# VectorE's main loop written out in a line, in a four-layer attention kernel

**Trace summary.** The page is one execution under the profiler, slowest core; times in us unless marked ns, Lnnn a source line. Parts: engine busy times, 40 slices in busy tenths (PEclk is TensorE's granted clock), DMA queues, the critical chain, the costliest instruction groups (busy, mean ns, idle before and its releaser), DMA issues.

```text
span 4594.3 us, 127885 instructions
## 1 busy us (share of the span) xinstructions
PE 4326.0 (94%) x38309; PEld 3617.0 (79%) x38309; DVE 3785.2 (82%) x10020; ACT 2755.3 (60%) x5761; POOL 2121.7 (46%) x2084
## 2 busy tenths in 40 slices
PE   1899999999999999999999999999999999999859
PEld 1678888888888888888888888888888888888745
DVE  2688888888888888888888888888888888888734
ACT  0466666666666666666666666666666666666522
POOL 0244444445544544444455445544544454455425
PEclk9899999999999999999999999999999999999979
DMA  3001000000000000000000000010000000000036
GB/s 96 17 20 30 19 27 27 29 17 29 27 29 17 27 29 20 26 27 29 17 29 27 29 17 29 27 29 17 27 29 19 28 27 29 17 29 25 19 83 262
DMA packets 127391, 156.21 MB, mean 34 GB/s; under 512 B 23925, under 2 KB 114362, under 8 KB 122618
## 3 DMA queue, kind: packets, MB, share of 16 engines
q1 hardware_dynamic: 127034, 152.93, 10.8%
HBM read 115.01 MB, written 37.88 MB: 33 GB/s over the span
## 4 chain that ended last, share of the span: by engine, by line
PE 82%; issue 6%; DVE 6%; POOL 1%; DMA 1%; DVEq 1%; ACT 1%; SPq 0%; ACTq 0%; POOLq 0%
PE bank L611 17%; PE bank L619 12%; PE bank L681 12%; PE bank L603 8%; PE bank L651 7%; PE bank L711 4%; PE bank L792 4%; PE bank L724 4%; PE bank L706 3%; PE bank L841 2%; PE bank L630 2%; DVE mx L1072 2%; DVE prob L1083 1%; PE bank L1459 1%; PE bank L1467 1%
## 5 line engine op out<-in xcount | busy, mean ns | idle before, releaser
L928 ACT ACTIVATE prob<-prob 128x512 f32<-128x512 f32 x1280 | 781.7, 635 | 656.7 <-DVE prob L1083 655.8
L1072 DVE TENSOR_REDUCE mx<-bank 128x4 f32<-128x512 f32 x1280 | 843.1, 680 | 74.8 <-PE bank L651 66.3
L1336 POOL TENSOR_TENSOR rs_ln<-ve_ln,half 128x2 f32<-128x2 f32 x320 | 226.0, 706 | 1428.8 <-DVE ve_ln L1051 1428.7
L1083 DVE TENSOR_TENSOR prob<-bank,mx 128x512 f32<-128x512 f32 x1280 | 850.0, 681 | 26.1 <-PE bank L681 7.6
L918 ACT ACTIVATE turned<-bank 128x512 f32<-128x512 f32 x960 | 546.5, 597 | 522.4 <-PE bank L603 400.9
L938 ACT ACTIVATE probT<-bank 128x512 f32<-128x512 f32 x1280 | 722.7, 601 | 175.7 <-PE bank L681 161.4
L681 PE MATMUL bank<-ident,prob 128*128 128x128 f32 x5120 | 760.9, 287 | 13.1 <-ACT prob L928 8.7
L681 PEld LDWEIGHTS bank<-ident,prob 128*128 128x128 f32 x5120 | 609.2, 148 | 108.1 <-issue 46.3
L611 PE MATMUL bank<-turned,shared 128*128 128x256 f32 x2560 | 614.7, 383 | 2.0 <-ACT turned L918 1.9
L611 PEld LDWEIGHTS bank<-turned,shared 128*128 128x128 f32 x2560 | 467.8, 191 | 78.3 <-issue 22.9
L1383 POOL TENSOR_SCALAR shared<-turned,half_of 128x512 f32<-128x512 f32 x256 | 399.4, 1570 | 138.6 <-ACT turned L918 138.6
(11 more groups left out here) (215 smaller groups left out, 8291.0 us busy)
## 6 DMA issues: line engine op xcount, KB each, us to landing
shared<-in_x SPq DMA_DIRECT2D x128, 256.0 KB, 3.8
CB<-in_ctx SPq DMA_DIRECT2D x64, 256.0 KB, 3.5
CC<-in_ctx SPq DMA_DIRECT2D x64, 256.0 KB, 2.7
mod<-mod_rows SPq DMA_DIRECT2D x64, 256.0 KB, 3.4
residual<-X SPq DMA_DIRECT2D x64, 256.0 KB, 3.6
out<-turned SPq DMA_DIRECT2D x16, 1024.0 KB, 4.8
turned<-residual SPq DMA_DIRECT2D x14, 1024.0 KB, 6.8
shared<-in_ctxb SPq DMA_DIRECT2D x2, 2048.0 KB, 7.4
```

The lines of the kernel that those rows point to most:

```text
L928: nc.scalar.activation(flat(t), flat(t), ACT.Exp, scale=SCALE[p]).then_inc(*st["act"].mark(f"exp.{b}{r}"))
L1072: nc.vector.tensor_reduce(m[:], banks.of(f"{att}.tile.{b}{r}")[:, :].rearrange("p (h t) -> p h t", h=4), AX, ALU.max)\
L1083: nc.vector.tensor_tensor(t[:], banks.of(f"{att}.tile.{b}{r}")[:, :].rearrange("p (h t) -> p h t", h=4), maxes.of(f"{att}.max.{b}{r}")[:]. ...
```

**Starting point.**

| | us |
|---|---|
| median of 3 runs | 4619.35 |
| lowest, highest | 4616.46, 4643.11 |
| the profiled execution's own time | 4596.14 |
| its span | 4594.3 |
| TensorE busy, matmuls | 4326.0 (94%) |
| VectorE busy | 3785.2 (82%) |
| ScalarE busy | 2755.3 (60%) |
| GpSimd busy | 2121.7 (46%) |
| chain that ended last: TensorE, issue, VectorE | 82%, 6%, 6% |

**Computes.**

```python
# layer 0 (twice: causal on itself, then on the context), 16 heads of 16
energy = jnp.einsum('bhsk,bhtk->bhst', Q, K)
lengths = jnp.sum(energy[:, :, 0, :] != 0, axis=-1)
energy = jnp.where(cols >= lengths[:, :, None, None], -jnp.inf, energy)
score = softmax(energy / sqrt(dk)); out = einsum(score, V) * m
x = layernorm(x + out)                      # ... then a feed-forward part and a third layernorm
# layer 1: two single-head attentions with three layernorms and a gated projection
# layer 2: context = softmax(x @ ctx.T) @ ctx; x = x + context
# layer 3: 8 heads of 32, residual, layernorm, U = (xn @ W_in.T + b_in) @ Bmat,
def step(s, u_t):
    s = silu(s @ A.T) + u_t                 # a scan over the 128 tokens
    return (s, s)
# x = residual + states @ Cmat + mod
```

**Modification.** Only VectorE's call of `drive` comes out otherwise: with `row >= NG` the first part writes out all 64 iterations with integer group numbers, so VectorE has no loop, no branch and no loop register, and each of its waits compares with a constant. `first` is 64 for it; the six draining iterations follow as before. For the other engines `row` is 1, and their loops are what they were. Order, operations, buffers and semaphores are unchanged.

```diff
+IN_ROW = {"dve": NG}
+
+
 def drive(eng, rings, handlers, engine, meanwhile=None):
 ...
-    for i in range(LAGS + 1):
+    row = IN_ROW.get(engine, 1)
+    first = NG if row >= NG else LAGS + 1
+    if first < NG:
+        assert (NG - first) % row == 0
+    for i in range(first):
         body(i, i, False)
-    if NG > LAGS + 1:
-        with eng.Fori(LAGS + 1, NG) as i:
-            body(i, LAGS + 1, True)
-    for i in range(max(NG, LAGS + 1), NG + LAGS):
+    n = first
+    if first < NG:
+        with eng.Fori(first, NG, row) as i:
+            for k in range(row):
+                body(i + k if k else i, first + k, True)
+        n += row
+    for i in range(NG, NG + LAGS):
         if meanwhile is not None and i == NG + LAGS - 2:
             meanwhile()
-        body(i, LAGS + 2 + i - NG, False)
+        body(i, n + i - NG, False)
```

**Estimate beforehand.** The prediction took TensorE to bound the main loop and subtracted its wait for nz_self at VectorE's branch: 4619.35 - 76.8 = about 4543 us, adding nothing for constants or instruction fetching; range 4520 to 4600 us.

**After the run.** The edit saved 3.0% of the run time.

| | before | after |
|---|---|---|
| median, us | 4627.85 (4 runs) | 4487.83 (4 runs) |
| lowest, highest | 4616.46, 4643.11 | 4484.39, 4489.65 |
| profiled execution's own time | 4596.14 | 4488.37 |
| its span | 4594.3 | 4486.6 |
| mean granted clock in it | 0.977 | 0.981 |

The ratio of the times is 0.9695, 95% interval 0.9661 to 0.9728: faster by 140 us by the medians, of which the two traces show 107.7 us (4594.3 - 4486.6). The median before is now that of four runs, 4627.85 us; the forecast was worked out from the median of the three known then, 4619.35 us. The forecast was 4543 us, with a range of 4520 to 4600.

What follows compares the result with a forecast made beforehand.

Steps and rivals of the forecast that it cites:

- TensorE sets the pace in the main loop: Main loop: TensorE is busy 2934.93 of 3000 us, idle only about 1.4 us per iteration of about 66 us.
- The branch of VectorE's loop is the cause: At VectorE's branch before nz_self: a 2.15 us stall, 56 times, makes TensorE wait 1.39 us at self_in.len, 76.8 us in all.
- The constants instead of register values: VectorE's waits: constants save register work on an engine that has slack; no gain was counted for them.
- The wait on the path goes completely: At self_in.len: nz_self would end before TensorE's values matmuls, winning 76.8 us; the stall's other 0.8 us brings nothing.
- No more than its idle time can be won: Main loop: TensorE's own work stays, capping the gain at 65 us of 3000, some 80 us over 57 iterations.
- The base of the sum: Whole kernel: the time before, 4619.35 us, from which the 76.8 us wait was subtracted.
- The other side: VectorE's straight program runs dry two or three times per iteration, 2 us each: about 4700 us; slower by over 1%, 0.06.

**Why the prediction was right in its cause and too small in its size.**

**TensorE sets the pace in the main loop: right.** It waited once per iteration for VectorE at the place of the change and on almost nothing else; taking this wait away shortened every iteration, and the changed kernel's 3000 us of main loop hold 2.8% more of VectorE's instructions.

**The branch of VectorE's loop is the cause: right, and shown.** VectorE stood still for 2.15 us at the jump back to the top of its list. TensorE's matmul self_in.len reads nz_self, the first result of that list, and waited 1.37 us for it in the mean (76.8 us in 56 waits). The main cause of the measured 140 us is this stall, in a place that TensorE needs at once. With the jump kept but moved to a place where VectorE had 1.34 us to spare, the kernel took 4533.21 us instead of the original's 4624.13 on the same chip. With no jump at all but a 2.4 us operation in its place, TensorE waited 73.7 us and the kernel took 4608.08 us, where the original took 4597.8. With a jump over a few instructions in this place it took 4493.77 us, with no gap. So what costs is that VectorE stands still just there, and what stops it is no taken jump as such but the one back over the whole body. That its instructions are fetched anew fits the DMA, and was not tested by itself: the instruction queue moved 225 packets in 3000 us before and 96 after, and with the jump two of them began in the last 3.3 us ahead of nz_self at each of the 56 jumps. The second landed some 1.7 us before nz_self started; what fills the rest of the stall is not shown. The Trainium skill, in "Runtime: NRT & Kernel Launch", section "Instruction fetch mechanics", says that prefetch is purely sequential and that a taken branch to a target outside the current window of two pages must first fetch the target page. The trace agrees: the jump over the body came with two packets and a stall of 2.15 us, the one over a few instructions with no gap.

**The constants instead of register values: right that they bring nothing to speak of.** The kernel with the 2.4 us operation has them and, with a wait of about the same length (73.7 against 76.8 us in all), was 0.2% slower than the original that lacks them. The one run meant to part the two directly, with every iteration a loop of one trip, did not: its register work was folded away too (121,785 instructions).

**"The wait on the path goes completely": right. "No more than its idle time can be won", 76.8 to 80 us: wrong, the step that failed.** The prediction took the busy time of TensorE's matmuls, 2934.93 of 3000 us, as work that stays. It does not all stay. At full clock an iteration went from 65.92 to 64.09 us, 1.83 us less, not the 1.37 us of the wait; so of the stall's 2.15 us not some 0.8 but 0.3 us brought nothing. From the start of the matmuls ahead of self_in.len (those on the values) to self_in.len it gave 1.45 us, and the next two groups of matmuls 0.38 us more, with no idle time in the matmul rows: ScalarE's exponentials and a bank's release, late because VectorE was late, had held TensorE's weight loads by 0.16 and 0.24 us. 56 x 1.83 = 102 us explain most of what the traces differ by (4594.3 to 4486.6, 107.7 us). The changed kernel with a 2.0 us operation put where the jump had been shows the same from the other side: TensorE waited 0.92 us, and an iteration at full clock took 1.41 us longer, half a microsecond on top.

**The base of the sum: 4619.35 us, while the wait of 76.8 us was read from a trace of an execution of 4596.14.** The other 30 us or so of the 140 are there (the median of the original's four times was 4627.85) and go with the granted clock. In a second comparison the original's seven times were:

| clock | 0.962 | 0.966 | 0.968 | 0.968 | 0.969 | 0.971 | 0.974 |
|---|---|---|---|---|---|---|---|
| us | 4646.34 | 4634.07 | 4625.08 | 4624.13 | 4621.06 | 4616.64 | 4610.23 |

The changed kernel's were 4484.39 to 4489.65 us at 0.981 to 0.983. The traces show what a lowered clock does in one iteration: for some microseconds from self_in.len on, TensorE ran at the lower of its two levels, 1.2 GHz. The first 4 us behind this matmul and then the whole iteration of the changed kernel, one that took 65.48 us:

```profile
2115.45:2119.45 4.00, 4.00 (x26) 4.00 (x23) 2.39 (x9) 3.25 (x7) 2.97 (x4) 0.57 0.91 274
...
2115.45:2180.93 65.48, 65.28 (x593) 55.87 (x591) 56.72 (x155) 42.50 (x89) 32.16 (x33) 0.97 0.09 25
```

It did so in 13 of 57 iterations of the changed kernel's trace, without any wait ahead of it, and in 25 of 57 of the original's. The kernel with the 2.4 us operation shows a worse stretch, of which this is one of five iterations in a row, its first 4 us and the whole:

```profile
3367.00:3371.00 4.00, 4.00 (x20) 4.00 (x21) 3.01 (x10) 3.47 (x7) 1.09 (x2) 0.50 0.80 253
...
3367.00:3435.00 68.00, 66.79 (x590) 57.10 (x590) 58.88 (x156) 42.58 (x88) 32.06 (x33) 0.95 0.08 24
```

There the clock was down through the whole first 4 us, and an iteration took 68 us instead of 65.9. Each of the original's two traces (4596.14 and 4591.77 us) has one such iteration. That its longer executions hold more of them, or more lowered iterations of the shorter kind, fits their clock; no trace was taken of one, and it stays inferred. Shown is that a wait of this length in this place brings the low and spread clock with it: the kernel with the 2.4 us operation had 0.970 to 0.976, those without the wait 0.980 to 0.983, and the one with a wait of 0.92 us 0.980 to 0.981.

**The other side did not come.** The forecast feared that the long straight program would run dry two or three times per iteration. No idle time above 0.3 us in which VectorE waited for nothing that the profile shows was left in its main loop.

**What to carry to other kernels.**

Where an engine's loop stalls at its jump back, ask which step of another engine waits right behind that place; either write the loop out, or turn the list (its first steps go to the end, with a lag less by one) so that the jump falls where the engine has slack. When you price a wait of TensorE, add what its releaser's lateness holds up behind it, read at the weight loads and not at the busy time of pipelined matmuls, and compare whole iterations at the same granted clock. Look at the clocks of the timed runs beside that of the profiled one before a sum is put on their median.

**What the runs showed of the hardware.**

- VectorE's jump back over a body of 120 steps took about 2.1 us each time (96.0 and 95.7 us in 45 of them, in two traces), with two 8 KB packets of the instruction queue at each; a two-trip loop around one wait took no time that the rows show.
- In the changed kernel TensorE's clock fell behind self_in.len in 13 of 57 iterations though TensorE had not waited, at 1.39 us each (65.48 against 64.09 us).
- The original's times lay 26 us higher on one chip (4624.13 us) than on another (4597.8 us), its clock lower (0.962 to 0.974 against 0.971 to 0.979), while two kernels without the wait, the one with loops of one trip and the one with the two-trip loop, took 4491.26 us on the first and 4493.77 us on the second.
